# Six score banks of a rotary 16-head attention, divided three and three and handed out one head at a time

## The edit

Layer 4 gets three maximum banks and three exponential banks in place of four and two; layer 0 keeps four and two. In layer 4 VectorE now takes the maxima of each head with an instruction of its own over 128x512 numbers, as soon as that head's product is there, and counts heads in place of slots in `max_done`. The maximum product of every head, not only of head 0, now waits until the head three before it has been reduced; the exponential product of a head waits until the head three before it is finished. `maxima_of` turns a number of heads into the count that VectorE has reached: half of it in layer 0, the number itself in layer 4.

```diff
-MAX_RING, EXP_RING = 4, 2
+RINGS = {True: (4, 2), False: (3, 3)}
...
+        MAX_RING, EXP_RING = RINGS[causal]
         max_bank = s.ps("max_bank", [P, MAX_RING, T])
         exp_bank = s.ps("exp_bank", [P, EXP_RING, T])
...
+        def maxima_of(heads):
+
+            return (heads + 1) // 2 if causal else heads
...
-                if g == 0:
-                    wait_positive(pe, max_done, max_head(b, u, g) // 2 - 1)
+                if g == 0 or not causal:
+                    wait_positive(pe, max_done, maxima_of(max_head(b, u, g) - MAX_RING + 1))
...
-                        pe.wait_ge(max_done, b.at(SLOTS, (seq * QUADS + j + 1) * PER_QUAD))
+                        pe.wait_ge(max_done, maxima_of(b.at(2 * SLOTS, (seq * QUADS + j + 1) * 2 * PER_QUAD)))
...
-                        dve.wait_ge(max_scores, m + 2)
-                        nc.vector.reduce_max(M[:, j % 2, col:col + 9:8],
-                                             max_bank[:, m % MAX_RING:m % MAX_RING + 2, 0:W[t]], AX.X)\
-                            .then_inc(max_done, 1)
+                        if causal:
+                            dve.wait_ge(max_scores, m + 2)
+                            nc.vector.reduce_max(M[:, j % 2, col:col + 9:8],
+                                                 max_bank[:, m % MAX_RING:m % MAX_RING + 2, 0:W[t]], AX.X)\
+                                .then_inc(max_done, 1)
+                        for g in range(0 if causal else 2):
+                            dve.wait_ge(max_scores, m + g + 1)
+                            nc.vector.reduce_max(M[:, j % 2, col + 8 * g:col + 8 * g + 1],
+                                                 max_bank[:, (m + g) % MAX_RING, 0:W[t]], AX.X)\
+                                .then_inc(max_done, 1)
```

## The program it belongs to

```python
xq = jnp.einsum('bsh,oh->bso', x, wq).reshape(B, S, nh, hd)
xk = jnp.einsum('bsh,oh->bso', x, wk).reshape(B, S, nh, hd)
xv = jnp.einsum('bsh,oh->bso', x, wv).reshape(B, S, nh, hd)
cos, sin = _rope_cos_sin(S, hd)
xq = _apply_rope(xq.astype(jnp.float32), cos, sin).astype(x.dtype)
xk = _apply_rope(xk.astype(jnp.float32), cos, sin).astype(x.dtype)
scores = jnp.einsum('bqhd,bkhd->bhqk', xq, xk) / np.sqrt(hd)
probs = jax.nn.softmax(scores.astype(jnp.float32), axis=-1).astype(xq.dtype)
out = jnp.einsum('bhqk,bkhd->bqhd', probs, xv).reshape(B, S, nh * hd)
return jnp.einsum('bso,ho->bsh', out, wo)
```

## The kernel as it stood

| | us |
|---|---|
| median of 3 runs (lowest to highest) | 5290.38 (5280.85 to 5298.69) |
| the profiled execution: its own time | 5283.7 |
| its span, first to last instruction | 5281.9 |
| layer 4 in the span, about | 2876 to 3835 |
| PE busy in the span | 4112.5 (78%) |
| DVE busy in the span | 3060.0 (58%) |
| ACT busy in the span | 2392.0 (45%) |

### Profiler output for the unedited kernel

How to read it: one execution, slowest core, us unless ns; L and a number is a source line. 1 busy time by engine, 2 the same in 40 slices (tenths; PEclk the granted TensorE clock), 3 DMA queues, 4 the chain that set the end, 5 groups by cost and what they waited for, 6 DMA issues and landing times. The chain is left out here.

```text
span 5281.9 us, 176501 instructions
## 1 busy us (share of the span) xinstructions
PE 4112.5 (78%) x73118; PEld 2462.2 (47%) x73118; DVE 3060.0 (58%) x6496; ACT 2392.0 (45%) x5497; POOL 1815.6 (34%) x2620
## 2 busy tenths in 40 slices
PE   4888888448189999995490899999947799996555
PEld 1333333348045555554380233333335689883224
DVE  5555553434366666664343777777486555515887
ACT  1555555125045555541250477777635433313443
POOL 3343433130655555550406322323012233302441
PEclk9889887579599999996795799999977799997777
DMA  2111110211100000001111111111001211162001
GB/s 73 48 49 47 49 43 19 75 51 52 39 2 2 2 2 2 2 2 36 51 52 45 50 46 43 48 43 45 13 8 66 83 40 40 23 208 69 20 24 34
DMA packets 252920, 218.05 MB, mean 41 GB/s; under 512 B 63683, under 2 KB 221316, under 8 KB 252550
## 3 DMA queue, kind: packets, MB, share of 16 engines
q1 hardware_dynamic: 244358, 196.20, 12.1%
q0 software_dynamic: 8192, 16.79, 1.0%
HBM read 139.24 MB, written 73.14 MB: 40 GB/s over the span
## 5 line engine op out<-in xcount | busy, mean ns | idle before, releaser
L687 DVE TENSOR_REDUCE l_M<-l_max_bank 128x2 f32<-128x1024 f32 (+3 forms) x1024 | 1033.5, 1024 | 600.8 <-PE l_max_bank L501 365.8
L647 ACT ACTIVATE l_probs<-l_exp_bank 128x512 f32<-128x512 f32 (+3 forms) x2048 | 953.3, 520 | 616.1 <-PE l_exp_bank L517 606.1
L517 PE MATMUL l_exp_bank<-l_QS,l_KS 49*128 49x512 bf16 (+3 forms) x2048 | 660.4, 364 | 83.8 <-ACT l_probs L647 70.3
L495 PE MATMUL l_max_bank<-l_KS,l_QS 48*128 48x512 bf16 (+3 forms) x2048 | 603.4, 369 | 70.7 <-DMA l_KS<-l_parts_dram 45.6
L479 PE MATMUL l_out_bank<-l_probs,l_V 128*32 128x256 f32 (+2 forms) x6144 | 556.3, 443 | 24.0 <-ACT l_heads_out L603 22.2
L397 POOL TENSOR_SCALAR_AFFINE_SELECT l_probs<-l_probs 128x256 f32<-128x256 f32 x512 | 209.3, 409 | 525.9 <-ACT l_probs L647 523.3
L517 PEld LDWEIGHTS l_exp_bank<-l_QS,l_KS 49*128 49x128 bf16 x2048 | 175.8, 94 | 375.3 <-ACT l_probs L647 351.2
L495 PEld LDWEIGHTS l_max_bank<-l_KS,l_QS 48*128 48x128 bf16 x2048 | 155.1, 97 | 332.8 <-issue 161.3
L871 POOL DMA_INDIRECT l_back<-main_sorted_out,l_index x128 | 122.2, 954 | 413.3 <-issue 413.3
L1826 DVE TENSOR_REDUCE l_M<-l_max_bank 128x4 f32<-128x512 f32 x256 | 175.6, 686 | 136.3 <-PE l_max_bank L1640 136.1
L436 POOL TENSOR_TENSOR l_qk<-l_qk,l_cos 128x512 f32<-128x512 f32 x32 | 40.5, 1267 | 571.8 <-ACT l_rot L621 571.8
(11 more groups left out here) (420 smaller groups left out, 10285.6 us busy)
## 6 DMA issues: line engine op xcount, KB each, us to landing
l_parts_dram<-l_parts SPq DMA_DIRECT2D x64, 384.0 KB, 2.5
l_fir_band<-in_dr_short_dram SPq DMA_DIRECT2D x16, 1024.0 KB, 6.2
l_fir_band<-in_dr_long_dram SPq DMA_DIRECT2D x16, 1024.0 KB, 8.4
l_QS<-l_parts_dram SPq DMA_DIRECT2D x128, 96.0 KB
l_KS<-l_parts_dram SPq DMA_DIRECT2D x128, 96.0 KB
l_kqv_dram<-l_in_out SPq DMA_DIRECT2D x16, 768.0 KB, 3.6
l_core_ring<-l_kqv_dram SPq DMA_DIRECT2D x48, 256.0 KB, 3.2
l_rows<-main_sorted_in SPq DMA_DIRECT2D x152, 64.0 KB, 1.8
```

The lines of the kernel that those rows point to most:

```text
L495: return nc.tensor.matmul(max_bank[:, max_head(b, u, g) % MAX_RING, 0:W[t]], QS[64 * g:64 * g + ROWS, to, i, t * P:(t + 1) * P], KS[64 * g ...
L517: return nc.tensor.matmul(exp_bank[:, exp_head(b, u, n) % EXP_RING, Q0[kb]:T], KS[64 * g:64 * g + ROWS + 1, b.par, i, kb * P:(kb + 1) * P] ...
L647: nc.scalar.activation(probs[:, n, EXP_ORDER[h], Q0[kb]:T], exp_bank[:, e % EXP_RING, Q0[kb]:T], ACT.Exp, scale=float(D) ** -0.5).then_inc ...
L687: nc.vector.reduce_max(M[:, j % 2, col:col + 9:8], max_bank[:, m % MAX_RING:m % MAX_RING + 2, 0:W[t]], AX.X)\
```

## On the chip

Change in run time: -1.2%.

The changed kernel takes 5230.0 us (median of 4 runs, 5219.73 to 5238.83) against 5294.5 for the kernel before (4 runs, 5280.85 to 5301.51). The ratio is 0.9879, with a 95% interval from 0.9855 to 0.9903: faster by 1.2%, 1 us from the forecast. The profiled execution took 5232.35 us, and its span is 5230.3.

The account below looks back on a forecast made before the run. TensorE, VectorE and ScalarE wait for each other in a ring. Terms 48 + 3.2 + 3.3 + 3.4 - 2.2 = 56 us less, from 5283.7 or 5290.4, give 5228 or 5234; taken 5231, range 5212 to 5262.

Parts of the forecast that it names:

- What bounds, and the third exponential bank: Layer 4 full parts: engines wait in a ring; a third exponential bank removes odd slots' wait, 3.84 us a part.
- the 0.32: Odd slots of 12 pairs a part: value product comes 0.86 us after slot start against 0.54 in even slots.
- The reduction: VectorE in layer 4: split reductions begin 0.60 us apart, so a slot costs 1.20 in place of 1.13.
- Head 1's new wait: Odd slots: head 1's maximum product needs the even slot's first reduction, ready at 3237.84 against its turn at 3238.02; covered.
- The four pairs with copied heads: Four of 16 pairs a part: value product waits for ScalarE's copy behind both exponentials, 2.23 us; no gain taken.
- the last rival: The four pairs waiting for copied heads gain as well, 19 us more, 5212 us; chance 3%.
- the third rival: In most slots the wait only moves from exponential to maximum bank, within 15 us of 5290; chance 6%.
- first part with exponentials: Layer 4's first part with exponentials: gain 3.2 us, as its first microseconds run at a lower clock.
- The term of the maximum-only part: Layer 4's part with maximum scores alone: bound by VectorE, loses 32 x 0.07 = 2.2 us.
- the prediction's cover of 0.18: Odd slots: head 1's maximum product could go 0.18 us before its turn in TensorE's queue, so its wait is hidden.
- The term of the exponential-only part: Layer 4's part without maximum scores: odd slots fall from 0.82 to 0.54 us, gain 3.4, clock left as is.
- its first two rivals: VectorE takes the bound over, 5268 us or 5248 with half, chance 12%; ScalarE is late, 5255, chance 8%.

Follow-up runs that it names:

- The first two experiments: Kernel before with one reduction per head, against the kernel before: with four maximum and two exponential banks, ratio 1.0004; with three maximum and two exponential banks, 1.0009.
- The repeated run: The changed kernel measured once more, nothing altered, against the kernel before: 5232.7 us, ratio 0.9885.

## Afterwards

### Why the prediction held, step by step

**What bounds, and the third exponential bank.** Right in mechanism and size. Odd slots lost the 0.32, and the full part lost 54.39 - 50.65 = 3.74 us (3.7 forecast); 13 times that is 48.6 (48). One detail was wrong: even slots did wait before, in two of the twelve pairs, those behind a transpose of maxima at slots 12 and 28, counted from 0. There the value product of the even slot came 0.92 behind its start, that of the odd slot 0.56, and the pairs gained 0.41 each. The first two experiments show that it is the third exponential bank, and no other part of the change, that gives this.

**The reduction.** 0.69 long and 0.60 apart, as taken from layer 0. By the estimate of 0.66 that the prediction worked out from the Trainium skill (VectorE: DVE Perf Modes, "The TRN2 errata") four would take 2.64 and stretch the shortest pairs to that; the trace doesn't agree with it, for two of them take 2.42 and 2.43, the forecast's 2.4, and the third, behind the layer normalisation, 2.51.

**Head 1's new wait.** Covered in the twelve pairs, as forecast, by little: the kernel with two maximum banks, one reduction less of cover, pays 0.44 a pair. The add to X costs 0.15 (0.13 forecast). TensorE and VectorE there:

```profile
3268.80 0.64 PE L484 MATMUL l_out_bank<-l_probs,l_V 128*32 128x256 f32 x8
3269.52 0.66 PE L557 MATMUL l_misc<-main_identity,l_heads_out 128*128 128x128 f32 x4
```
```profile
3268.79 0.68 DVE L711 TENSOR_TENSOR main_X<-main_X,l_misc 128x512 f32<-128x512 f32 x1
```

The side matmul begins 0.72 behind the value product, where 0.57 is the rule.

**The four pairs with copied heads.** No gain, as forecast; the last rival falls. Timeline of TensorE in one, before and after:

```profile
3249.08 0.39 PE L517 MATMUL l_exp_bank<-l_QS,l_KS 49*128 49x512 bf16 x1 [0.35 <-ACT l_probs L647]
```

```profile
3248.84 0.60 PE L522 MATMUL l_exp_bank<-l_QS,l_KS 49*128 49x512 bf16 x2
...
3250.01 0.39 PE L500 MATMUL l_max_bank<-l_KS,l_QS 48*128 48x512 bf16 x1 [0.35 <-DVE l_M L698]
...
3251.08 0.64 PE L484 MATMUL l_out_bank<-l_probs,l_V 128*32 128x256 f32 x8 [0.68 <-ACT l_heads_out L608]
```

From the pair's products to the value product it is 2.24 again. One sign was wrong: the prediction expected exponential weight loads to go on waiting in these four pairs. They don't; in their place head 1's maximum product waits for VectorE, 0.35 here, since these even slots have no value product that would cover it. So in four of the 16 pairs the wait did change its place, as the third rival has it. It costs nothing, because the copy comes later still.

**The smaller parts, where three terms were mis-sized.** They cancel each other in part:

| | forecast, us gained | measured, us gained |
|---|---|---|
| 13 full parts | 48 | 710.6 - 660.0 = 50.6 |
| first part with exponentials | 3.2 | 54.61 - 54.14 = 0.5 |
| part 14 | 3.3 | 49.51 - 46.40 = 3.1 |
| part with exponentials alone | 3.4 | 56.47 - 45.09 = 11.4 |
| the end behind it | 0 | 19.67 - 18.75 = 0.9 |
| part with maximum scores alone | -2.2 | 67.56 - 72.78 = -5.2 |
| sum | 56 | 61.3 |

Layer 4 as a whole, from its first layer statistics to those of layer 5, went from 988.5 to 927.2: 61.3 as well. The first row is 2.0 more than 13 times 3.74, mainly since two parts of the kernel before, against one of the kernel after, hold 3.4 us at the lower clock and are longer for it (two of 55.84, one of 52.35).

The term of the maximum-only part left out the third bank. It priced the division alone, at 2.2; that costs 1.1, 67.6 to 68.7 with four banks. With three, the fourth product of a pair waits for VectorE, and the projection stands behind it. VectorE and TensorE there, kernel after:

```profile
2933.24 2.48 DVE L698 TENSOR_REDUCE l_M<-l_max_bank 128x1 f32<-128x512 f32 x4 [1.45 <-PE l_max_bank L500]
```
```profile
2932.59 1.03 PE L500 MATMUL l_max_bank<-l_KS,l_QS 48*128 48x512 bf16 x3
2933.99 0.61 PE L500 MATMUL l_max_bank<-l_KS,l_QS 48*128 48x512 bf16 x1 [0.36 <-DVE l_M L698]
2934.52 2.08 PE L542 MATMUL l_misc<-l_hT,l_w_q_swapped 128*128 128x512 f32 x2
2936.53 1.03 PE L500 MATMUL l_max_bank<-l_KS,l_QS 48*128 48x512 bf16 x3
```

Before, the four products of a pair had no such pause, and VectorE waited 0.57 or 1.01 where it now waits 1.45. From the first of the four projections to the transpose behind them it is 15.73 us in place of 10.61, which is the loss. A product takes 0.61 here in place of 0.39: the granted clock is 0.50 in this stretch, the level of 1.2 GHz, at which the prediction's cover of 0.18 doesn't hold. Not all of the loss is the ring's, since the kernel before had the level of 2.4 GHz from 2922.4 to 2929.2, in the same stretch. The division with four maximum banks, at the lower level in its first three of these pairs, takes 2.97 us for each where three banks take 3.93. So by an estimate the ring makes 4 x 0.96 = 3.8 us of the loss, and the clock most of the rest.

The first part with exponentials has a stretch at that level at its start, as before, and a second one that before doesn't have. Windows of the kernel after:

```profile
3007.00:3013.80 6.80, 6.80 (x41) 1.22 (x40) 4.91 (x9) 3.53 (x8) 0.00 (x0) 0.50 0.26 76
```

The repeated run has it too (and 53.6 us for the part). Nothing in the steps foresaw it, and it stands beside most of the gain that is missing here.

The term of the exponential-only part took the clock of before as given: 12 x 0.28, "and I leave that as it is". But with three banks it stays up: the granted clock is 1.00 in the window of the section on the result, against 0.82 in the same stretch of the kernel before:

```profile
3769.55:3826.02 56.47, 49.81 (x381) 15.92 (x377) 4.37 (x12) 37.63 (x72) 0.00 (x0) 0.82 0.00 1
```

**From the sum to the time.** The spans of the profiled executions lie 5281.9 - 5230.3 = 51.6 us apart, 10 less than layer 4 gained. Layer 0, which took 934.4 and 947.2 us with the same instructions, accounts for 12.8 of that, and the layers behind layer 4 gave 3 back. The medians of the runs are 64.5 and, in the repeated run, 59.3 apart, about what layer 4 shows. So that 5230 lies 1 us from the forecast is luck in part: layer 4 gave 5 us more than the sum, and the time from which the sum was taken varies by as much. The prediction also counted its first two rivals from 5284, and its forecast from the middle of 5284 and 5290, which makes those rivals 3 us too fast beside it.

### What to carry to other kernels

When engines wait for each other in a ring, look for the wait that ends last in each kind of slot and price that one; here 12 of 16 pairs wanted a third exponential bank and 4 wanted an earlier copy, and in three of those 4 the two edits together gave 0.67 where the copy alone gave 0.27 and the bank alone nothing. Smaller instructions can be worth doing for the buffers that they free, even if they gain nothing themselves: the division measures 1.0004, the third bank without it 1.0454. A cover that a wait gives is gone when that wait is taken away, and the parts at either end of a loop need a sum of their own.

### What the runs showed of the hardware

**The clock of the last parts goes with the ring.** The kernels with two exponential banks and the copy behind the exponentials (before, and the first two experiments) take 56.4 to 56.5 us for the part with exponentials alone; those with three or four take 42.4 to 45.1, but for the one without the division, whose clock falls in every part: 50.0. With two banks and the copy ahead it is 52.15. The window of the kernel before stands above (0.82); that of the kernel with two maximum and four exponential banks:

```profile
3792.89:3836.91 44.02, 36.45 (x382) 13.22 (x378) 4.16 (x13) 36.15 (x72) 0.00 (x0) 0.96 0.01 1
```

In the kernel before, the granted clock is at the level of 1.2 GHz from 3775.7 to 3786.0 and from 3789.4 to 3799.6, and at that of 2.4 GHz in the rest of the part; with the copy ahead there is one such stretch, 3802.6 to 3809.5. That shorter waits of TensorE kept the clock up would fit this, but no run shows which waits decide.

**Layer 0 is not the same twice.** In the ten profiles it took 930.7 to 950.7 us with the same instructions. Windows of its first 925 us, before and after:

```profile
25.00:950.00 925.00, 771.72 (x6916) 324.54 (x6916) 485.99 (x778) 467.39 (x1236) 349.35 (x669) 0.86 0.13 43
```
```profile
25.00:950.00 925.00, 785.17 (x6905) 329.65 (x6906) 479.76 (x748) 465.90 (x1234) 348.27 (x669) 0.84 0.14 43
```

The granted clock differs, 0.86 and 0.84. So two spans can differ by 10 us or more where no instruction does, and a gain of this size is read in its own layer.

**VectorE waits for GpSimd in one operation.** The layer normalisation's four instructions take 1.10 or 1.11 with GpSimd idle, 1.27 in the changed kernel with GpSimd at work beside them for 0.42, and 1.90 with GpSimd at work for 1.05 (3251.56 to 3252.61, above). The whole delay is in the first of the four: it ends 0.08 behind GpSimd's instruction in the one case and 0.09 in the other, and the next three take 0.33 or 0.34 each. The Trainium skill, Perfetto Trace Analysis, section "Optimizing Scalar/DVE Operations", says that the two share a read port of SBUF; these rows agree. The reductions, which read PSUM, kept their 0.60 beside GpSimd.
